# One activation for the reciprocal square root of five norms, and the last centring moved ahead

## The edit

In all five norms one activation, `Abs_reciprocal_sqrt`, reads the variance from PSUM and writes the reciprocal deviation. It has a table set of its own, which is loaded where the set for Ln and Exp was loaded ahead of a norm; the attention keeps Ln and Exp and its own load, so the number of loads stays. The first norm works by halves instead of over both halves at once, and VectorE follows each half. In the last norm TensorE adds the centred `x1` as soon as the first `rsd` is there, not the first `od`, and the 6 matmuls of `keep_warm` ahead of it (12 instructions) go. The banks of the last stage are renumbered for this. The semaphores between Ln and Exp are dropped.

```diff
-        CEN2_BANK, VAR2_BANKS, HID_BANKS, W2_BANKS = 4, (5, 6), ((0, 1, 2, 3), (4, 5, 6, 7)), (0, 1)
+        CEN2_BANK, VAR2_BANKS, HID_BANKS, W2_BANKS = 2, (0, 1), ((4, 5, 6, 7), (0, 1, 2, 3)), (4, 5)
...
             output_of((2, 3))
-            pe.wait_ge(lnL_ready, 1)
-            keep_warm(WARM[5], 2)
-
-            pe.wait_ge(od_ready, 1)
+
+            pe.wait_ge(rsL_ready, 1)
             mm(bank(CEN2_BANK), center32[:], x1[:], start=True, stop=False)
...
             def deviations(k, eps):
                 for c in range(2):
                     act.wait_ge(var_ready, 2 * k + c + 1)
-                    fn(half(rs, c), bank(VAR_BANKS[c]), ACT.Ln, bias=eps).then_inc(ln_done, 1)
-                    act.wait_ge(ln_done, 2 * k + c + 1)
-                    fn(half(rs, c), half(rs, c), ACT.Exp, scale=-0.5).then_inc(rs_ready, 1)
-
-            table(LOG_EXP)
+                    fn(half(rs, c), bank(VAR_BANKS[c]), ACT.Abs_reciprocal_sqrt, bias=eps).then_inc(rs_ready, 1)
+
+            table(ROOT)
...
-            act.wait_ge(var_ready, 2)
-            fn(rs[:].rearrange("p (c n) -> p c n", c=2), bank_pair(VAR_BANKS), ACT.Ln, bias=part("eps_a")).then_inc(ln_done, 2)
-            act.wait_ge(ln_done, 2)
-            fn(rs[:], rs[:], ACT.Exp, scale=-0.5).then_inc(rs_ready, 2)
+            deviations(LN_N1, part("eps_a"))
             table(GELU)
...
-            def logs_of(n):
+            def deviations_of(n):
 
                 act.wait_ge(varL_in, n + 1)
-                fn(rsd[:, 2 * n:2 * n + 2], bank_pair(VARL_BANKS[n]), ACT.Ln, bias=part("eps_b")).then_inc(lnL_ready, 1)
-
-            def inverses_of(n):
-                act.wait_ge(lnL_ready, n + 1)
-                fn(rsd[:, 2 * n:2 * n + 2], rsd[:, 2 * n:2 * n + 2], ACT.Exp, scale=-0.5).then_inc(rsL_ready, 1)
+                fn(rsd[:, 2 * n:2 * n + 2], bank_pair(VARL_BANKS[n]), ACT.Abs_reciprocal_sqrt, bias=part("eps_b")).then_inc(rsL_ready, 1)
...
             for c in range(2):
                 act.wait_ge(var2_in, c + 1)
-                fn(quarter(rs2, c), quarter(bank(VAR2_BANKS[c]), c), ACT.Ln, bias=part("eps_b")).then_inc(ln2_done, 1)
-            for c in range(2):
-                act.wait_ge(ln2_done, c + 1)
-                fn(quarter(rs2, c), quarter(rs2, c), ACT.Exp, scale=-0.5).then_inc(rs2_ready, 1)
+                fn(quarter(rs2, c), quarter(bank(VAR2_BANKS[c]), c), ACT.Abs_reciprocal_sqrt, bias=part("eps_b")).then_inc(rs2_ready, 1)
             table(GELU)
...
-            dve.wait_ge(rs_ready, 2)
-            for c in range(2):
+            for c in range(2):
+                dve.wait_ge(rs_ready, c + 1)
                 v.tensor_tensor(half(tn, c), bank(CEN_BANKS[c]), half(rs, c), ALU.mult).then_inc(tn_ready, 1)
```

More of the change, by code:

```diff
@@ L243, in build @@
             "prep_ready", "prep_taken", "cen_ready", "sq_ready", "var_ready"])
-        (ln_done, rs_ready, tn_ready, xb_ready, bias_ready, qkv_ready, conv0_ready, cg_ready,
+        (rs_ready, tn_ready, xb_ready, bias_ready, qkv_ready, conv0_ready, cg_ready,
          squares_ready, ks_ready, qs_ready) = map(sem, [
-            "ln_done", "rs_ready", "tn_ready", "xb_ready", "bias_ready", "qkv_ready", "conv0_ready",
+            "rs_ready", "tn_ready", "xb_ready", "bias_ready", "qkv_ready", "conv0_ready",
             "cg_ready", "squares_ready", "ks_ready", "qs_ready"])
@@ L267, in build @@
             "cenL_in", "sqL_ready", "varL_in"])
-        (lnL_ready, rsL_ready, out_in, od_ready, acc_ready, cen2_in, sq2_ready, var2_in, ln2_done, rs2_ready,
+        (rsL_ready, out_in, od_ready, acc_ready, cen2_in, sq2_ready, var2_in, rs2_ready,
          tn2_ready, h_in) = map(sem, [
-            "lnL_ready", "rsL_ready", "out_in", "od_ready", "acc_ready", "cen2_in", "sq2_ready", "var2_in",
-            "ln2_done", "rs2_ready", "tn2_ready", "h_in"])
+            "rsL_ready", "out_in", "od_ready", "acc_ready", "cen2_in", "sq2_ready", "var2_in",
+            "rs2_ready", "tn2_ready", "h_in"])
         (h_ready, w2_in, fin_ready) = map(sem, [
@@ L627, in _ @@
             LOG_EXP, GELU, SILU, SOFTPLUS = "natural_log_exp_and_others", "gelu_and_others", "silu_and_others", "softplus"
+            ROOT = "abs_reciprocal_sqrt_and_small"
             table = nc.scalar.preload_act_table_set
@@ L772, in _ @@
             square_last(1, 0)
[L773 to L776, removed]
+            deviations_of(0)
+            deviations_of(1)
             act.wait_ge(cen2_in, 1)
```

## The computation

```python
x = gelu(ln2d(conv1x1(inp, p1_w, p1_b), n1_g, n1_b))
...   # depthwise convolutions, channel attention, concatenation, gelu
y = x + inp
x = conv1x1(ln2d(y, n2_g, n2_b), f1_w, f1_b)
x1, x2 = jnp.split(x, 2, axis=1)
x = conv1x1(x1 * x2, f2_w, f2_b) + y
...
xn = _ln(xn, ln1_g, ln1_b)            # (x - m) * lax.rsqrt(v + EPS) * g + b
...
y = dt * jnp.sum(Bs * Cs, axis=-1, keepdims=True) + xc * D
y = y * jax.nn.silu(z)
y = _ln(y, nrm_g, nrm_b) @ out_w
...
agg = (o1 + flip(o2) + flip(o3) + flip(o4)) / 4.0
x = agg + shortcut
h = _ln(x, ln2_g, ln2_b)
h = gelu(h @ w1 + b1, approximate=False) @ w2 + b2
return h + x
```

## Baseline

| | before |
|---|---|
| median of 3 runs | 85.86 us (85.86 to 86.01) |
| profiled execution, its own time | 86.08 us |
| its span on the slowest core | 84.3 us |
| spans of the 8 cores | 83.1 to 84.3 us |
| granted TensorE clock, mean by core | 0.982 to 0.998 |
| busy: TensorE, VectorE, ScalarE | 74.3, 39.1, 48.6 us |
| share of the chain that ended last: TensorE, ScalarE, VectorE | 66%, 19%, 7% |

### One profiled run, no edit

One profiled execution on the slowest core, in us unless ns is written; L12 is line 12 of the kernel. 1 busy time (PEld: TensorE's weight loads), 2 busy tenths in 40 slices (PEclk: granted clock), 3 DMA queues, 4 the chain that ended last, 5 costly groups with the idle time before them and its releaser, 6 DMA issues.

```text
span 84.3 us, 1466 instructions; the slowest of 8 cores (83.1 to 84.3 us)
## 1 busy us (share of the span) xinstructions
PE 74.3 (88%) x584; PEld 49.7 (59%) x584; DVE 39.1 (46%) x101; ACT 48.6 (58%) x84; POOL 7.1 (8%) x16
## 2 busy tenths in 40 slices
PE   5999996986989779998999999999998999998640
PEld 5775895642767345446986776366734546786410
DVE  4400038946495404408960032558938950581230
ACT  6003695246974876579829136397198678704950
POOL 7006601920000000000000000000000000000000
PEclk9999999999999999999999999999999999999996
DMA  0979993000000000000019100000000000000002
GB/s 16 186 223 295 305 307 142 11 0 0 0 0 8 4 0 0 0 0 0 0 39 236 65 0 0 0 0 0 0 0 0 0 0 8 0 0 0 0 0 70
DMA packets 1574, 4.04 MB, mean 48 GB/s; under 512 B 336, under 2 KB 592, under 8 KB 1568
## 3 DMA queue, kind: packets, MB, share of 16 engines
q1 hardware_dynamic: 1568, 3.95, 16.9%
HBM read 3.11 MB, written 0.15 MB: 39 GB/s over the span
## 4 chain that ended last, share of the span: by engine, by line
PE 66%; ACT 19%; DVE 7%; issue 3%; ACTq 1%; DVEq 0%
PE ps L471 15%; PE ps L304 6%; PE ps L348 4%; PE ps L508 4%; PE ps L583 3%; PE ps L496 3%; PE ps L447 3%; PE ps L482 3%; PE ps L319 3%; PE ps L308 2%; PE ps L606 2%; PE ps L324 2%; PE ps L401 2%; ACT rs L638 2%; PE ps L490 2%
## 5 line engine op out<-in xcount | busy, mean ns | idle before, releaser
L471 PE MATMUL ps<-x_tok,pack_d_sb 128*128 128x288 f32 (+1 forms) x48 | 12.9, 422 | 0.0
L304 PE MATMUL ps<-idle 128*128 128x128 f32 x70 | 10.7, 302 | 1.0 <-DVE idle L803 1.0
L471 PEld LDWEIGHTS ps<-x_tok,pack_d_sb 128*128 128x128 f32 x48 | 8.8, 189 | 3.9 <-issue 1.2
L304 PEld LDWEIGHTS ps<-idle 128*128 128x128 f32 x70 | 9.8, 211 | 2.0 <-DVE idle L803 1.0
L348 PE MATMUL ps<-xa,pack_q_sb 128*32 128x288 f32 x48 | 6.5, 407 | 0.6 <-DVE xb L832 0.6
L965 DVE SCALAR_TENSOR_TENSOR yb<-xc,pack_c_sb,zs 128x576 f32<-128x576 f32 (+1 forms) x4 | 3.4, 841 | 7.8 <-ACT xc L724 7.8
L724 ACT ACTIVATE xc<-ps,pack_c_sb 128x576 f32<-128x576 f32 (+1 forms) x4 | 3.0, 762 | 6.3 <-PE ps L471 6.3
L348 PE MATMUL ps<-xb,pack_q_sb 128*32 128x288 f32 x48 | 6.4, 407 | 0.0
L308 PE MATMUL ps<-sq,mean 128*128 128x288 f32 x12 | 4.0, 435 | 0.7 <-ACT sq L700 0.6
L348 PEld LDWEIGHTS ps<-xa,pack_q_sb 128*32 128x32 f32 x48 | 2.9, 110 | 2.3 <-DVE xa L830 0.8
L826 DVE TENSOR_TENSOR tn<-ps,rs 128x288 f32<-128x288 f32 x2 | 0.8, 453 | 7.0 <-ACT rs L650 7.0
(11 more groups left out here) (201 smaller groups left out, 147.4 us busy)
## 6 DMA issues: line engine op xcount, KB each, us to landing
pack_r_sb<-pack_r SPq DMA_DIRECT2D x1, 966.5 KB, 10.3
pack_d_sb<-pack_d SPq DMA_DIRECT2D x1, 640.0 KB, 11.4
x_tok<-x_tok SPq DMA_DIRECT2D x3, 169.0 KB, 2.9
pack_q_sb<-pack_q SPq DMA_DIRECT2D x1, 408.0 KB, 6.0
pack_c_sb<-pack_c SPq DMA_DIRECT2D x1, 373.5 KB, 11.9
pack_b_sb<-pack_b SPq DMA_DIRECT2D x1, 330.0 KB, 4.9
pack_x_sb<-pack_x SPq DMA_DIRECT2D x1, 288.0 KB, 3.7
x_tok<-x_tok SPq DMA_DIRECT2D x1, 168.8 KB, 3.0
```

What stands on the lines that cost most here:

```text
L304: mm(ps[:, b, 0:P], idle[:], idle[:], start=True, stop=True)
L471: last = mm(bank(2 * sl + i, COLS[kind]), w_conv[:, kind, k], window(x2_tok if kind else x1_tok, kind, dirs[i], k), start=(k == 0), stop=( ...
```

## A guess before measuring

The prediction took the bound to be the chain of ScalarE's Ln, Exp, then VectorE or a table load, plus TensorE in the last stretch. 0.6 + 0.45 + 0.44 + 1.5 + 0.42 = 3.4 us off 85.86 gave 82.4 us (81.8 to 83.3).

## Measured

The edit saved 3.8% of the run time.

The changed kernel takes 82.8 us (median of 82.55, 82.68, 82.96 and 83.90 us) where the kernel before takes 85.9 us. The ratio is 0.9622, with a 95% interval of 0.9595 to 0.9649: 3.25 us less (3.0 to 3.5). Ratios leave out executions in which a core or a die was held up, of either kernel, such as the one of 83.90 us.

A forecast was written before the change was run, and what follows sets the result against it.

The forecast's parts named there:

- The last centring, 1.5 us: Last norm: five matmuls at 0.49 us directly behind the output matmuls end at 74.96 instead of 76.50 us, gaining 1.5 us.
- x1 ahead of the od: Last norm: centred x1 follows the output matmuls at once, ahead of the four od; part of the 1.5 us term.
- The second pair of od in time: Last norm: the second od pair can begin at 72.52 us, takes some 0.8 us, and does not delay TensorE.
- First norm, 0.6 us: First norm: second half's deviation about 1.0 us earlier, but TensorE idles only 0.64 us before the convolutions, so 0.6 us gained.
- Second and third norm, one Exp each, 0.45 and 0.44 us: Second and third norm: one Exp leaves the chain in each, gaining 0.45 us and 0.44 us.
- Same cost for activation and table load: All norms: the new activation lasts as long as the Ln it replaces, and a table load costs what it did.
- The Exp that stood before the last load: Last stretch: the last Exp stood directly before the Gelu table load, so its 0.42 us is gained whole.
- The clock risk: End of kernel: without keep-warm work the granted clock falls, giving 86.5 us; chance of slower 0.03.

## Looking back

### Why the prediction came out as it did

**The outcome.** The forecast was 82.4 us, from a sum of 3.4 us, and 82.8 us was measured, with 3.25 us less than before. The direction and the mechanism held. The term of the last centring was too large (1.5 us, measured 1.35), that of the first norm too small (0.6 us, measured 0.71), and one reading behind the risk was not sound. That the forecast sum equals the 3.4 us of the stretches owes something to luck, since the two misses nearly cancel.

**The main cause.** There are two, and the first is the larger. ScalarE's second pass (the Exp) stood on the critical chain in four places; with the new activation alone, and the last centring left as it was, the kernel took 1.86 us less by the times and 2.0 us less by the stretches between events in the traces. The other is the last norm's centring, where 12 keep-warm instructions stood ahead of it on TensorE: with the change made and only these put back, the kernel was 1.5 us slower by the times, and the stretch from the end of the output matmuls to the end of the centring went from 2.63 back to 3.97 us, the length before: 1.34 us.

**The last centring, 1.5 us: mis-sized by 0.15 us.** The prediction took five matmuls at 0.49 us right behind the output matmuls, 2.44 us. They took 2.63 us, and 1.35 us was gained. The first matmul of 128 rows behind the output matmuls, which have 64 rows and 32 columns of weights, takes 0.19 us more: x1 took 0.68 us there, but 0.49 us behind keep-warm instructions. Before, the keep-warm group bore this: its 12 instructions took 1.53 us, while the 18 ahead of the convolutions take 2.01 us, 0.112 us each, at which pace 12 take 1.34 us. So only 1.34 of the 1.53 us could go.

**x1 ahead of the od: right that it runs there, but not a source of the gain.** The prediction let x1 follow the output matmuls at once and did not part the earlier wait from the missing keep-warm work. With x1 waiting for the first od as before, and no keep-warm work, the kernel took 0.9607 of the time before, against 0.9622 for the change. The first pair of od is done 0.3 us before TensorE is free, so x1 doesn't wait for it.

**The second pair of od in time: right.** It is done 0.79 us behind the output matmuls, while x1 and the first pair are still being centred. Here the activation and the order meet. With the new order and Ln and Exp kept, the pair came 1.51 us behind them, late enough to stretch the four od matmuls from 1.95 to 2.14 us, and the kernel gained 1.10 us. The prediction had no such term, because it summed both parts together.

**First norm, 0.6 us, capped by TensorE's queue: the mechanism right, the cap 0.1 us too low.** ScalarE was forecast about 1.0 us earlier and began the table load 1.07 us earlier behind its first square (2.32 instead of 3.39 us), and 0.71 us came through. The prediction counted TensorE's idle time of 0.64 us alone; the first convolution also starts 0.07 us ahead of the end of the last keep-warm instruction. With 6 keep-warm instructions fewer the convolutions started another 0.37 us earlier and waited for VectorE's copy again, which shows that the queue was the limit. Dropping the Exp and working by halves were not run apart. By the rows before, without the Exp the joint Ln would have ended at 9.89 us instead of 10.67 us, 0.78 us earlier; that is more than came through, so by this estimate the halves added nothing here.

**Second and third norm, one Exp each, 0.45 and 0.44 us: right.** Measured 0.43 and 0.47 us: one Exp of the first half each, not both.

**Same cost for activation and table load: right.** 501 ns against the Ln's 493 ns; 1.28 us for each load. The Exp that stood before the last load gave 0.43 us, where 0.42 us was forecast. The Trainium skill (ScalarE: Activation LUTs, "What ACT_TABLE_LOAD costs") counts about 2.66 us for a switch, load and drain; here ScalarE's activation before a load ended at 10.67 us and the next began at 11.98 us, 1.31 us in all. The measurement decides, and since the number of switches stays the same, neither figure moves the sum.

**The clock risk: it did not happen, and its evidence was weak.** The prediction named as the way to slower that without keep-warm work the clock falls to its lower level at the end, and read the 1.11 us per matmul at the start as the lower clock level. But the granted clock is recorded as 1.00 there too (3.4 to 5.6 us, slowest core, before and after), so the row shows slow matmuls and not the level. In the last norm after the change no matmul is as slow as that: from 71.03 to 73.66 us, and from there to 78.90 us, the granted clock (1.00, behind the five busy times) is full, and the four od matmuls take 1.95 us as before.

```profile
71.03:73.66 2.63, 2.62 (x10) 1.74 (x10) 2.28 (x5) 0.00 (x0) 0.00 (x0) 1.00 0.00 0
```

TensorE was busy for 2.62 of the 2.63 us, with real work in place of the idle one.

**What stays open.** The measured times give 3.0 to 3.5 us, the stretches 3.4 us; the difference is within the interval. Why the matmuls of the first 5.6 to 7 us are slow was not tried, nor why the first matmul behind the output matmuls takes 0.19 us more.

### What to carry to other kernels

Keep-warm work stands in the engine's queue like any other. Once what it bridged got shorter, it became the limit here, for 1.34 us in the last norm and 0.37 us in the first, so look at it again with every gain on the engines that TensorE waited for. When a pass of ScalarE goes, count it once for each place where the next step waited for it, not once for each instruction: here 8 activations and 3.8 us of ScalarE's busy time went, and 2.0 us of the kernel's. Before crediting a moved wait, look whether what it waits for was already done; here it was done 0.3 us early, and the removal beside it had the whole effect.

### What the runs showed of the hardware

- The first matmul of 128 rows behind ones with 64 rows and 32 columns of weights takes 0.19 us more than in a steady row (0.68 against 0.49 us for 288 columns), on every core of every kernel without the keep-warm group there. With the group there its 12 instructions take 1.53 us on every core, 0.19 us more than at their pace elsewhere. The cause was not tried.
- At the start the records show a granted clock of 1.00 while a matmul of 288 columns takes 1.11 us, against 0.49 us later: full clock in the record was no proof of full pace here.
- Stretches of the same program mostly repeat within 0.04 us between cores and executions (24.28 to 24.30 us for the token stage; the last stretch of the kernel before has two cores of eight that are 0.05 and 0.2 us longer), while the first loads shift the whole by about one microsecond. Such stretches settle differences that the times leave open.
